# Interleaving the four heads of a Toeplitz kernel in DRAM and reading it back in two transfers by lags

## The edit

`kern` in DRAM holds, for each of the two copies, lag by lag the values of all four heads next to each other (a row of 639·4 numbers), where it held eight rows of 639. The reads into `t_raw` become two, by lags (0 to 255, 256 to 511), each with 128 packets of 4 KB, where four reads of 128 packets of 2 KB each fetched one head. `t_raw` is therefore [lag, head], and ScalarE and VectorE read it with a stride of four numbers, two heads by 256 lags at a time (still 512 numbers per partition, four instructions each); `t_hi` and `t_lo` keep their layout. TensorE sums lags 0 to 255 of all heads first, then lags 256 to 511. All four `t_lo` are formed ahead of the first mask. The idle matmuls of `BUSY_READ` go from 22 to 20.

```diff
+PIECES = [slice(0, L // 2), slice(L // 2, L)]
+PAIRS = [slice(0, HPC // 2), slice(HPC // 2, HPC)]
+TOEPLITZ = [(at, pair) for at in PIECES for pair in PAIRS]
-TOEPLITZ = [(h, slice(0, L)) for h in range(HPC)]
-BUSY_WRITE, BUSY_READ, BUSY_MASK = 11, 22, 8
+BUSY_WRITE, BUSY_READ, BUSY_MASK = 11, 20, 8
-    kern = nc.dram_tensor("kern", [COPIES * HPC, KROW], F32, kind="Internal").ap()
+    kern = nc.dram_tensor("kern", [COPIES, KROW * HPC], F32, kind="Internal").ap()
-        t_raw = early.enter_context(nc.sbuf_tensor("t_raw", [P, HPC, L], F32))
+        t_raw = shifted.enter_context(nc.sbuf_tensor("t_raw", [P, L, HPC], F32))
+    def head_first(t):
+        return t.rearrange("p q h -> p h q")
             sp.wait_ge(kf_ready, 1)
-            sp.dma_start(kern[:, P - 1:KROW].rearrange("h (a b) -> a h b", b=NB),
-                         k_f[:].rearrange("a r (h b) -> a (r h) b", b=NB)).then_inc(kern_in, 16)
+            sp.dma_start(kern[:, (P - 1) * HPC:].rearrange("r (a x) -> a r x", x=NB * HPC), k_f[:]).then_inc(kern_in, 16)
             sp.wait_ge(kern_zero, 16)
             sp.wait_ge(kern_in, 16)
-            for i, (h, at) in enumerate(TOEPLITZ):
-                sp.dma_start(t_raw[:, h, at], bass.AP(tensor=kern.tensor, offset=h * KROW + at.start,
-                                                      ap=[[COPIES, P // COPIES], [HPC * KROW + 1, COPIES], [1, at.stop - at.start]])).then_inc(in_t[i], 16)
-            for i in range(len(TOEPLITZ)):
+            for i, at in enumerate(PIECES):
+                shifted_rows = bass.AP(tensor=kern.tensor, offset=at.start * HPC,
+                                       ap=[[COPIES * HPC, P // COPIES], [(KROW + 1) * HPC, COPIES], [1, (at.stop - at.start) * HPC]])
+                sp.dma_start(t_raw[:, at].rearrange("p q h -> p (q h)"), shifted_rows).then_inc(in_t[i], 16)
+            for i in range(len(PIECES)):
                 sp.wait_ge(in_t[i], 16)
-            pk = PK[0:NA, 0:HPC * NB].rearrange("a (h b) -> a h b", b=NB)
+            pk = PK[0:NA, 0:HPC * NB].rearrange("a (b h) -> a h b", h=HPC)
-            arrivals = {(h, at.start): i + 1 for i, (h, at) in enumerate(TOEPLITZ)}
+            def lag_blocks(h, i, blocks_of_t, inputs):
+                sums = CONV[h][:, 0:KB * BATCH].rearrange("p (k b) -> p k b", b=BATCH)
+                for d in range(i * KB // 2, (i + 1) * KB // 2):
+                    for x in inputs:
+                        last = pe.matmul(sums[:, d:KB], blocks_of_t[:, h, block(d)], x[:, 0:KB - d, h],
+                                         start=(d == 0 and x is a_hi4 and blocks_of_t is t_hi),
+                                         stop=(d == KB - 1 and blocks_of_t is t_lo), skip_group_check=True)
+                return last
+
+            for g in range(len(PAIRS)):
+                heads = range(HPC)[PAIRS[g]]
+                pe.wait_ge(t_high, g + 1)
+                for h in heads:
+                    lag_blocks(h, 0, t_hi, (a_hi4, a_lo4))
+                pe.wait_ge(t_low, g + 1)
+                for h in heads:
+                    lag_blocks(h, 0, t_lo, (a_hi4,))
             for h in range(HPC):
-                ...
+                if h % (HPC // 2) == 0:
+                    pe.wait_ge(t_low, len(PAIRS) + h // (HPC // 2) + 1)
+                lag_blocks(h, 1, t_hi, (a_hi4, a_lo4))
+                lag_blocks(h, 1, t_lo, (a_hi4,)).then_inc(conv_done, 1)
             def toeplitz_high(i):
-                h, at = TOEPLITZ[i]
-                act.wait_ge(in_t[i], 16)
-                act.activation(t_hi[:, h, at], t_raw[:, h, at], ACT.Copy).then_inc(t_high, 1)
+                at, pair = TOEPLITZ[i]
+                act.wait_ge(in_t[i // len(PAIRS)], 16)
+                act.activation(t_hi[:, pair, at], head_first(t_raw[:, at, pair]), ACT.Copy).then_inc(t_high, 1)
             def toeplitz_low(i):
-                h, at = TOEPLITZ[i]
+                at, pair = TOEPLITZ[i]
                 dve.wait_ge(t_high, i + 1)
-                dve.tensor_tensor(t_lo[:, h, at], t_raw[:, h, at], t_hi[:, h, at].bitcast(F32), ALU.subtract).then_inc(t_low, 1)
+                dve.tensor_tensor(t_lo[:, pair, at], head_first(t_raw[:, at, pair]), t_hi[:, pair, at].bitcast(F32), ALU.subtract).then_inc(t_low, 1)
-            toeplitz_low(0)
-            toeplitz_low(1)
+            for i in range(len(TOEPLITZ)):
+                toeplitz_low(i)
             after(n_mask)
             mask(0)
-            toeplitz_low(2)
             mask(1)
-            toeplitz_low(3)
```

More of the change, by code:

```diff
@@ L150, in build @@
         marg = tables.enter_context(nc.sbuf_tensor("marg", [P, HPC * NG + HPC], F32))
-        k_f = tables.enter_context(nc.sbuf_tensor("k_f", [NA, COPIES, HPC * NB], F32))
+        k_f = tables.enter_context(nc.sbuf_tensor("k_f", [NA, COPIES, NB * HPC], F32))
+        zeros = tables.enter_context(nc.sbuf_tensor("zeros", [COPIES, (P - 1) * HPC], F32))
     w_t = sb("w_t", [P, KB, L])
@@ L180, in build @@
     drow, dm, onehot = sb("drow", [1, HPC]), sb("dm", [1, HPC, NB]), sb("onehot", [1, NA])
-    zeros = sb("zeros", [COPIES * HPC, P - 1])
     len_i, len_f, cmask = sb("len_i", [P, BATCH], I32), sb("len_f", [P, BATCH]), sb("cmask", [P, KB, BATCH])
-    with ExitStack() as early:
-        t_raw = early.enter_context(nc.sbuf_tensor("t_raw", [P, HPC, L], F32))
     with ExitStack() as early:
@@ L195, in build @@
     lmask = sb("lmask", [P, RB, BATCH])
+    with ExitStack() as shifted:
+        t_raw = shifted.enter_context(nc.sbuf_tensor("t_raw", [P, L, HPC], F32))
     r_f = sb("r_f", [P, 2, RB, TOK])
@@ L220, in build @@
     in_w = [sem(f"in_w{i}") for i in range(RING)]
-    in_t = [sem(f"in_t{i}") for i in range(len(TOEPLITZ))]
+    in_t = [sem(f"in_t{i}") for i in range(len(PIECES))]
     kern_zero, kern_in, out_done = sem("kern_zero"), sem("kern_in"), sem("out_done")
@@ L303, in _ @@
             sp.wait_ge(consts_set, 1)
-            sp.dma_start(kern[:, 0:P - 1], zeros[:]).then_inc(kern_zero, 16)
+            sp.dma_start(kern[:, 0:(P - 1) * HPC], zeros[:]).then_inc(kern_zero, 16)
             sp.dma_start(len_i[:], bass.AP(tensor=length.tensor, offset=0, ap=[[0, P], [1, BATCH]])).then_inc(in_len, 16)
             sp.wait_ge(kf_ready, 1)
-            sp.dma_start(kern[:, P - 1:KROW].rearrange("h (a b) -> a h b", b=NB),
-                         k_f[:].rearrange("a r (h b) -> a (r h) b", b=NB)).then_inc(kern_in, 16)
+            sp.dma_start(kern[:, (P - 1) * HPC:].rearrange("r (a x) -> a r x", x=NB * HPC), k_f[:]).then_inc(kern_in, 16)
             sp.wait_ge(kern_zero, 16)
             sp.wait_ge(kern_in, 16)
-            for i, (h, at) in enumerate(TOEPLITZ):
-                sp.dma_start(t_raw[:, h, at], bass.AP(tensor=kern.tensor, offset=h * KROW + at.start,
-                                                      ap=[[COPIES, P // COPIES], [HPC * KROW + 1, COPIES], [1, at.stop - at.start]])).then_inc(in_t[i], 16)
-            for i in range(len(TOEPLITZ)):
+            for i, at in enumerate(PIECES):
[3 more added lines that the diff above has]
+            for i in range(len(PIECES)):
                 sp.wait_ge(in_t[i], 16)
@@ L431, in _ @@
             pe.wait_ge(xr_lo, 1)
-            arrivals = {(h, at.start): i + 1 for i, (h, at) in enumerate(TOEPLITZ)}
-            for h in range(HPC):
[L434 to L447, removed]
+            def lag_blocks(h, i, blocks_of_t, inputs):
[14 more added lines that the diff above has]
+                    lag_blocks(h, 0, t_lo, (a_hi4,))
+            for h in range(HPC):
+                if h % (HPC // 2) == 0:
+                    pe.wait_ge(t_low, len(PAIRS) + h // (HPC // 2) + 1)
+                lag_blocks(h, 1, t_hi, (a_hi4, a_lo4))
+                lag_blocks(h, 1, t_lo, (a_hi4,)).then_inc(conv_done, 1)
             def gate_up(n, c, mv_hi, mv_lo, halves=None):
@@ L684, in _ @@
             high_part(BY_ACT, 0)
-            for i in range(HPC):
+            for i in range(len(TOEPLITZ)):
                 toeplitz_high(i)
```

## The computation

```
# layer 0, condition: a long convolution along the 512 positions, per head
K = 2 * Re( sum_n Ct[h, n] * exp(dtA[h, n] * l) )           # [32, 512], l = 0..511
y = causal_convolution(x, K) + x * D[:, None]
y = y * (position < length)
x = x + ffn0(y)          # silu(y w1') * (y w3') w2', 512 -> 1792 -> 512, block-scaled weights
# layer 1: LoRA gate/up/down (512 -> 1376 -> 512), then a ternary 512x512 linear, gelu
x = x + L1_ffn(L1_cond(x))
```

## The kernel as it stood

| what | before |
|---|---|
| time, median of 3 runs | 177.93 us (177.71 to 179.31) |
| the profiled execution | 178.44 us |
| its span, slowest core (core 6) | 176.7 us |
| span of core 3, the shortest | 173.8 us |
| PE / DVE / ACT busy | 94% / 72% / 63% |
| PE busy from 28.4 to 47.4 us | 18.82 of 19.00 us |
| DMA share from 28.4 to 47.4 us | 1.00, at 308 GB/s |
| DMA, four `t_raw` reads, 256 KB each | 5.5 us median from issue to landing |
| PE granted clock | 0.9 or more in every slice |

### Its profile

One profiled execution on the slowest core, in us unless ns is written; L12 is line 12 of the kernel. 1 busy time (PEld: TensorE's weight loads), 2 busy tenths in 40 slices (PEclk: granted clock), 3 DMA queues, 4 the chain that ended last, 5 costly groups with the idle time before them and its releaser, 6 DMA issues.

```text
span 176.7 us, 3755 instructions; the slowest of 8 cores (173.8 to 176.7 us)
## 1 busy us (share of the span) xinstructions
PE 166.4 (94%) x1261; PEld 151.2 (86%) x1262; DVE 128.0 (72%) x256; ACT 110.4 (63%) x228; POOL 5.8 (3%) x30
## 2 busy tenths in 40 slices
PE   6768998999999999999999999999999999999980
PEld 1223498999999999999999999999999999998770
DVE  3789676878999997963699966696666677104584
ACT  3549455688599999977484775516654856315172
POOL 3540000000000000000000000000000000000000
PEclk9999999999999999999999999999999999999999
DMA  2572819999965557787299999635730000000003
GB/s 27 127 301 66 213 22 278 273 314 319 361 208 182 178 184 237 267 267 271 69 313 284 269 336 344 244 98 221 265 127 0 4 0 0 0 0 2 4 0 119
DMA packets 6372, 30.00 MB, mean 170 GB/s; under 512 B 1362, under 2 KB 1618, under 8 KB 4690
## 3 DMA queue, kind: packets, MB, share of 16 engines
q1 hardware_dynamic: 5922, 27.67, 49.4%
q10 hardware_dynamic: 432, 2.10, 3.4%
HBM read 29.22 MB, written 0.54 MB: 169 GB/s over the span
## 4 chain that ended last, share of the span: by engine, by line
PE 68%; DMA 11%; DVE 8%; issue 5%; ACT 4%; SPq 1%; DVEq 0%; ACTq 0%
PE bank L395 23%; PE bank L397 23%; PE bank L396 23%; DMA w_raw<-w 5%; DMA t_raw<-kern 4%; DVE w_raw L862 2%; DVE w_low L871 1%; DMA kern<-k_f 1%; SPq L313 1%; DMA par_sb<-par 1%; ACT w_raw L620 1%; DVE exp_f L821 1%; ACT y_b L799 1%; ACT v_f L793 0%; DVE exp_mag_f L821 0%
## 5 line engine op out<-in xcount | busy, mean ns | idle before, releaser
L871 DVE TENSOR_TENSOR w_low<-w_raw,w_high 128x512 fp32r<-128x512 f32 (+3 forms) x53 | 58.4, 1115 | 12.5 <-ACT w_high L637 12.2
L637 ACT ACTIVATE w_high<-w_raw 128x512 fp32r<-128x512 f32 (+3 forms) x53 | 50.0, 967 | 5.0 <-DVE w_raw L862 3.1
L395 PE MATMUL bank<-y_hi,w_high 128*128 128x256 f32 x112 | 31.7, 283 | 0.6 <-DVE y_lo L1015 0.5
L397 PE MATMUL bank<-y_hi,w_low 128*128 128x256 f32 x112 | 31.5, 281 | 0.0
L396 PE MATMUL bank<-y_lo,w_high 128*128 128x256 f32 x112 | 31.5, 281 | 0.0
L395 PE MATMUL bank<-a_hi,w_high 128*128 128x256 f32 x104 | 29.3, 281 | 0.0
L397 PE MATMUL bank<-a_hi,w_low 128*128 128x256 f32 x104 | 29.2, 281 | 0.0
L396 PE MATMUL bank<-a_lo,w_high 128*128 128x256 f32 x104 | 29.2, 280 | 0.0
L698 ACT ACTIVATE h_hi<-act_f 128x256 fp32r<-128x256 f32 x25 | 10.3, 412 | 21.2 <-DVE act_f L1045 21.2
L395 PEld LDWEIGHTS bank<-y_hi,w_high 128*128 128x128 f32 x112 | 21.1, 189 | 1.0 <-issue 1.0
L397 PE MATMUL bank<-h_hi,w_low 128*128 128x256 f32 x78 | 21.9, 281 | 0.0
(11 more groups left out here) (176 smaller groups left out, 288.3 us busy)
## 6 DMA issues: line engine op xcount, KB each, us to landing
w_raw<-w SPq DMA_DIRECT2D x11, 1152.0 KB, 7.8
w_raw<-w SPq DMA_DIRECT2D x12, 768.0 KB, 8.6
w_raw<-w ACTq DMA_DIRECT2D x2, 768.0 KB, 10.8
t_raw<-kern SPq DMA_DIRECT2D x4, 256.0 KB, 5.5
w_raw<-wa SPq DMA_DIRECT2D x1, 1024.0 KB, 6.2
w_t<-wq SPq DMA_DIRECT2D x1, 1024.0 KB, 14.7
x_r<-x_rev ACTq DMA_DIRECT2D x1, 512.0 KB, 6.3
x_n<-x_nat SPq DMA_DIRECT2D x1, 512.0 KB, 17.0
```

The costliest lines, as they stand in the source:

```text
L395: pe.matmul(out_ap, st_hi, mv_hi, start=start, stop=False, skip_group_check=True)
L397: return pe.matmul(out_ap, st_lo, mv_hi, start=False, stop=stop, skip_group_check=True)
L637: act.activation(high(n, cols), raw(n, cols), ACT.Copy).then_inc(w_hi_done[part], 1)
L871: dve.tensor_tensor(low(n, cols), raw(n, cols), high(n, cols).bitcast(F32), ALU.subtract).then_inc(w_lo_done[part], 1)
```

## On the chip

Run time went up by 1.6%.

The changed kernel took 181.35 us (180.03 to 182.15), the kernel before 178.19 beside it: a ratio of 1.0161, interval 1.0083 to 1.024. It is slower, as the whole interval lies above 1; how much slower, between 0.8% and 2.4%, stays open. The profiled execution took 181.29 us, with a span of 179.5 us on its slowest cores, 2 and 7, where the span before was 176.7.

A forecast was written before the change was run, and what follows sets the result against it. The prediction saw one chain from writing `kern` to the first weight matmuls as the bound: minus 2.0 for earlier landing, plus 1.5 for work behind it, a few tenths fewer stalls, altogether minus 0.9: 177.0 us, 175.0 to 178.9.

The forecast's parts named there:

- one chain to the first weight matmul: Write `kern`, read `t_raw`, split, convolve, mask, start weight matmuls; TensorE hardly stops after, so that start sets the end.
- the first landing at 20.5 and the last at 22.3 us: Reads into `t_raw`: first half megabyte near 20.5 us, second near 22.3, from two transfers in place of four.
- the last landing come 2.0 us earlier: Reads into `t_raw`: two issues instead of four and packets twice as long bring the last landing some 2 us earlier.
- the sums end 1.5 us later behind it: Behind the last landing: two conversions per engine and 24 matmuls; sums end about 4.2 us after it, before 2.6.
- strided reads I put at the price of contiguous ones, since the count is the same: Conversions into `t_hi` and `t_lo`: reading `t_raw` with a stride adds no time.
- the expected few tenths: DMA-bound stretch behind the weight start: weights coming 2 us earlier may remove a few tenths of stalls.
- The rival that it named: Bytes set the landing, strided reads add half to both conversions: weights 1.5 us later, 179.4 us; slower by over 1%: 0.09.

## Looking back

### Why the prediction was wrong

The prediction was 177.0 us, 175.0 to 178.9; the time was 181.35.

**What held.** It read the kernel as one chain to the first weight matmul, with the rest of the time fixed behind it: from that matmul to the end it is 147.6 us before and 147.8 after, on average. It expected the first landing at 20.5 and the last at 22.3 us; they came at 20.52 and 21.96 on average, and at 21.1 to 21.3 and 22.3 to 22.5 on the two slowest cores.

**The sum, in its own terms.** The prediction let the last landing come 2.0 us earlier, the sums end 1.5 us later behind it (4.2 less 2.6, so 1.6 by its own numbers), and the time from the sums to the weights stay as it was. On the mean of the cores the last landing came 1.51 us earlier. The sums ended 6.23 us behind it where they had ended 3.11, so 3.12 us later, twice the term; and from the sums to the weights it took 1.87 us in place of 1.31. Together that is 2.17 us later. The four steps below are what made up the difference.

**The step that failed first: "strided reads I put at the price of contiguous ones, since the count is the same".** The main cause of the measured loss, its largest single part, is this: 0.97 of the 2.17 us by which the mean start of the weights moved. With every fourth number read, the copy of 128x512 on ScalarE went from 0.63 to 1.13 us and the subtraction on VectorE from 0.69 to 1.10. One of each stands between the first landing and the point from which TensorE has work almost without a break. Six cores of the changed kernel took 9.20 to 9.37 us from the first landing to the first weight matmul; with contiguous reads, nothing else changed (lags and heads are mixed up by this), seven cores took 8.23 to 8.28: about 0.97 us. The stride alone, put into the kernel before, made it slower by a ratio of 1.0081 (1.0029 to 1.0133) and its mean start of the weights 1.05 us later. The Trainium skill, page "SBUF — State Buffer", section "Specifications (TRN2)", states that a line of SBUF has 16 bytes and that full bandwidth needs two hits or more on a line. The trace agrees: four float32 apart, each number lies on a line of its own, and the two instructions took 0.50 and 0.41 us more. No run read with another stride, so that it is the lines is not shown.

**The second: the gain was measured from the last landing, and the path runs from the first.** The prediction set 2.0 us of earlier landing against 1.5 us of added work behind it. But all sums now start after half a megabyte has landed, 0.73 us later than the quarter of before (the mean first landing is 20.26 to 20.79 us in all eight kernels with the two transfers, 19.73 and 19.79 in the two with four), and from then on TensorE is short of time, not of data. With the transfers alone, and everything behind them as before, the weights followed the first landing by 7.56 us on every core, where it was 8.10 on average: 0.54 us saved against 0.73 lost. The kernel was not faster for it but slower, by a ratio of 1.0072 (1.0013 to 1.013, two executions); its latest start was 0.8 us later than before. Whether the size of the transfers or the layout in DRAM makes the first landing later was not tried. The weight loads that were issued 1.5 us earlier, too, were worth nothing on average, against the expected few tenths: from the first weight matmul to the end it took 147.8 us, not less than the 147.6 of before.

**The third: the tail behind the sums was taken over unchanged.** The order by lags finishes the four heads one right after the other, within two microseconds, so masks and splits pile up behind the last. With contiguous reads and two transfers, the order by lags against one head after the other, it is 8.26 against 7.56 us from the first landing to the weights: 0.70 us. It lies behind the sums: from their end to the weights it takes 1.87 against 1.15 us.

**The fourth, not foreseen: the clock.** Late cores leave TensorE idle before the sums, and in the profile two of eight cores ran part of them at a granted clock of 0.50, after 2.13 and 2.23 us without work. They took 10.31 and 10.58 us from first landing to weights, where the others took about 9.23, and they are the slowest cores. The change also took away two of the idle matmuls ahead of the sums, which is an estimated 0.4 us of work (thirty of them took 6.63 us); whether the two alone would have kept the clock was not tried. Of the four executions of the changed kernel, the one in which no core had a mean clock under 0.993 took 180.03 us, and the three with a core at 0.981 to 0.985 took 181.29 to 182.15. Halved cores also hid the largest cause: with contiguous reads alone the time stayed at 181.33 us, since in the profile one core fell to half clock after 1.92 us of idle time.

**The rival that it named.** Its strongest way to slower, 179.4 us, needed a landing that moves by under 0.5 us and strided reads that add half to both conversions. The reads added more than half (0.63 to 1.13 and 0.69 to 1.10 us), but the last landing came 1.5 us earlier. So the price that it tied to an unmoved landing was due although the landing moved.

**The parts together.** On average over the cores the weights start 2.17 us later: 0.73 for the first landing, less 0.54 for sums that no longer wait for later landings, plus 0.70 for the order, 0.97 for the stride, and 0.30 for the clock (1.35 and 1.08 us on two of eight cores), in all 2.16. Each part is the difference between two neighbouring kernels on the way from before to after, so they add up by construction; what bears out the stride is the kernel before with strided reads put in (1.05 us later), and a pair of kernels with 24 idle matmuls ahead of the sums instead of 20, strided and contiguous (9.21 against 8.26 us from the first landing to the weights, 0.95). The latest start moved by 0.97 us more than the mean, as it lies 1.62 us above it after and 0.65 before; 3.14 us in all. That the median time rose by 3.16 is closer than one profiled execution of each kernel can promise: between these two the longest span rose by 2.8. The 0.30 and the 0.97 change from one execution to the next.

On the time of the slowest core alone the shares stay uncertain. With 24 idle matmuls, and no halved clock in either profile, the strided kernel measured a ratio of 1.0144 (1.0048 to 1.0239, two executions) and the contiguous one 1.0088 (1.004 to 1.0136). So the stride is worth about 0.0056 there, or 0.0081 by the kernel before with the stride put in, and the two transfers alone cost 0.0072; the intervals overlap, and which of the two weighs more on the slowest core is not shown. Why the first landings scatter by two microseconds over the cores was not tried.

### What to carry to other kernels

When a transfer is made larger, ask whether the consumer is bound from the first landing or from the last: here the last came 1.5 us earlier and the start of the work was set by the first, 0.73 us later. A layout that makes packets longer and leaves a strided read on the critical path has to pay for that read, so measure one such instruction before changing the layout; and finish outputs one at a time where another engine has work on each.

### What the runs showed of the hardware

- Reading every fourth float32 from SBUF made a 128x512 copy on ScalarE 1.13 us instead of 0.63, and a subtraction on VectorE with one such input of two 1.10 us instead of 0.69. The output and the other input were contiguous.
- TensorE fell to a granted clock of 0.50 after idle stretches of 1.92, 2.13 and 2.23 us on three cores; on another, 2.08 us left the clock at 1.00.
- Landing was faster with the two transfers of 4 KB packets: on average the megabyte was complete 6.35 us after the first issue (15.61 to 21.96), where four transfers of 2 KB packets took 7.69 (15.78 to 23.47). In the other seven runs with two transfers it was 5.9 to 6.7, in the other one with four 7.8. The layout in DRAM differed as well.
